# A graph layer on 8192 nodes: panels written out, the second result's y read ahead, statistics in PSUM, a region re-loaded as 16 transfers

**Profile.** One profiled execution on the slowest core, in us unless ns is written; L12 is line 12 of the kernel. 1 busy time (PEld: TensorE's weight loads), 2 busy tenths in 40 slices (PEclk: granted clock), 3 DMA queues, 4 the chain that ended last, 5 costly groups with the idle time before them and its releaser, 6 DMA issues.

```text
span 1862.6 us, 32900 instructions
## 1 busy us (share of the span) xinstructions
PE 1738.9 (93%) x8448; PEld 1494.0 (80%) x8448; DVE 1319.2 (71%) x2306; ACT 1306.5 (70%) x4152; POOL 1307.9 (70%) x1030
## 2 busy tenths in 40 slices
PE   4887999999999999999999999999999999999766
PEld 3666888878887888878888788878888788887655
DVE  6996777767776777767777677767777677776556
ACT  4666777767777777767777677767777677775333
POOL 3565777767777777767777677767777677775332
PEclk9999999999999999999999999999999999999789
DMA  9987998889898888979899798979988898998462
GB/s 267 290 243 198 266 257 231 258 229 251 234 270 241 218 258 249 271 195 269 239 268 237 223 269 231 260 212 267 242 251 257 214 257 243 261 265 224 122 174 80
DMA packets 308265, 441.87 MB, mean 237 GB/s; under 512 B 12384, under 2 KB 164192, under 8 KB 308064
## 3 DMA queue, kind: packets, MB, share of 16 engines
q1 hardware_dynamic: 291936, 423.14, 82.9%
q10 hardware_dynamic: 16128, 16.39, 2.8%
HBM read 422.97 MB, written 16.52 MB: 236 GB/s over the span
## 4 chain that ended last, share of the span: by engine, by line
PE 85%; DVE 7%; DMA 3%; issue 3%; SPq 1%; ACT 1%; ACTq 0%; DVEq 0%
PE out L443 12%; PE out L441 12%; PE out L442 11%; PE tr L359 11%; PE out2a L420 6%; PE out2a L423 6%; PE out2a L426 6%; PE out2b L420 6%; PE out2b L423 6%; PE out2b L426 6%; DMA squares<-in_adj 1%; DVE col_lo L797 1%; DMA acc<-y_rows 1%; PE proj L387 1%; DVE col_t L780 1%
## 5 line engine op out<-in xcount | busy, mean ns | idle before, releaser
L345 POOL TENSOR_TENSOR row_lo<-odd,row_hi 128x512 fp32r<-128x512 f32 x512 | 657.5, 1295 | 273.3 <-ACT row_hi L542 272.5
L345 POOL TENSOR_TENSOR row_lo<-even,row_hi 128x512 fp32r<-128x512 f32 x512 | 660.3, 1299 | 266.2 <-ACT row_hi L542 265.2
L553 ACT ACTIVATE col_hi<-tr 128x512 fp32r<-128x512 f32 x512 | 306.0, 598 | 424.0 <-PE tr L359 423.4
L359 PE MATMUL tr<-ident,even 128*128 128x128 f32 x2048 | 563.8, 276 | 35.6 <-issue 23.7
L797 DVE TENSOR_TENSOR col_lo<-col_t,col_hi 128x512 fp32r<-128x512 f32 x512 | 353.4, 690 | 223.2 <-ACT col_hi L553 223.2
L797 DVE TENSOR_TENSOR col_lo<-tr,col_hi 128x512 fp32r<-128x512 f32 x512 | 351.7, 687 | 208.8 <-ACT col_hi L553 186.2
L441 PE MATMUL out<-col_hi,h_hi 128*128 128x512 f32 x1024 | 451.6, 441 | 39.0 <-DVE col_lo L797 31.2
L359 PEld LDWEIGHTS tr<-ident,even 128*128 128x128 f32 x2048 | 411.1, 201 | 58.0 <-issue 36.3
L780 DVE STREAM_TRANSPOSE col_t<-squares 128x512 f32<-128x512 f32 x512 | 367.0, 717 | 95.8 <-DMA squares<-in_adj 59.3
L443 PE MATMUL out<-col_hi,h_lo 128*128 128x512 f32 x1024 | 409.8, 400 | 0.0
L442 PE MATMUL out<-col_lo,h_hi 128*128 128x512 f32 x1024 | 402.3, 393 | 0.0
(11 more groups left out here) (75 smaller groups left out, 1737.8 us busy)
## 6 DMA issues: line engine op xcount, KB each, us to landing
even<-in_adj SPq DMA_DIRECT2D x128, 1024.0 KB, 6.8
squares<-in_adj SPq DMA_DIRECT2D x256, 512.0 KB, 10.5
odd<-in_adj SPq DMA_DIRECT2D x128, 1024.0 KB, 13.2
rows<-in_x ACTq DMA_DIRECT2D x16, 256.0 KB, 3.3
hp_hi<-h_hi_rows SPq DMA_DIRECT2D x15, 256.0 KB, 12.9
hp_lo<-h_lo_rows SPq DMA_DIRECT2D x15, 256.0 KB, 12.3
y_rows<-rows ACTq DMA_DIRECT2D x15, 256.0 KB, 8.3
acc<-in_x SPq DMA_DIRECT2D x8, 256.0 KB, 9.7
```

The costliest lines, as they stand in the source:

```text
L345: nc.gpsimd.tensor_tensor(row_lo[:, k % RING, :], row_tile(k), row_hi[:, k % RING, :].bitcast(F32), ALU.subtract).then_inc(row_lo_done, 1)
L359: return nc.tensor.transpose(tr[k // 2 % 2][:, P * t:P * t + P], source.rearrange("p (k c) -> p c k", c=Q)[:, tile, :], ident[:, :])
L553: nc.scalar.activation(col_hi[:, slot, :], source, ACT.Copy, accum_out=colsum[:, Q * c + tile, half:half + 1]).then_inc(col_hi_done, 1)
```

**Starting point.**

| what | value |
|---|---|
| median of 3 runs | 1870.96 us (1869.05 to 1875.66) |
| profiled execution: time, span | 1864.42 us, 1862.6 us |
| granted TensorE clock, mean | 0.98 |
| busy: TensorE, its weight loads | 1738.9 us (93%), 1494.0 us (80%) |
| busy: VectorE, ScalarE, GpSimd | 1319.2, 1306.5, 1307.9 us (71, 70, 70%) |
| DMA | 441.87 MB, mean 237 GB/s |
| a block of 4 units between 250 and 380 us | 6.48 us |
| squares<-in_adj: transfers, size, us to landing | 256, 512 KB, 10.5 |
| even and odd<-in_adj: us to landing | 6.8 and 13.2 |

**Task.**

```python
h = jnp.maximum(_layernorm(x, axis=-1), 0.0)          # x is 8192 x 128, float32

def _message(X, A, W):
    deg = jnp.sum(A, axis=1, keepdims=True)
    A_norm = A / jnp.where(deg > 0, deg, 1.0)
    return A_norm @ X @ W

x = x + _message(h, adj, W_in) + _message(h, adj.T, W_out)   # adj is 8192 x 8192, float32
```

**Modification.** The loops over panels are written out. Layer norm's intermediate statistics move, most of them, from SBUF to PSUM, and its Newton step has one operation fewer. A region of squares is loaded by 16 transfers of a quarter of its rows each, in an order that alternates between partitions 0 to 63 and 64 to 127. In the last panel y is loaded two chunks ahead into the buffers of h's halves; a chunk is projected in a block's first unit and finished in its fourth; and one chunk fewer (11) is left to the end.

```diff
...
     FINISHED_IN = {2: 0, 4: 2, 5: 1, 6: 4, 7: 3, 8: 6, 9: 5, 10: 8, 11: 7, 12: 10, 13: 9, 14: 12, 15: 11}
-    TAIL = (11, 13, 15)
+    TAIL = (13, 15)
     FINISH_ORDER = list(FINISHED_IN.values()) + [13, 15, 14]
...
         out1_sb = sb("out1_sb", [P, BW])
-        mean_var = out1_sb[:, 0:2 * TILES].rearrange("p (t v) -> p t v", v=2)
-        var_eps = out1_sb[:, 2 * TILES:3 * TILES]
-        std = out1_sb[:, 3 * TILES:4 * TILES]
-        rstd = out1_sb[:, 4 * TILES:5 * TILES]
-        stats = out1_sb[:, 5 * TILES:5 * TILES + 12 * Q].rearrange("p (t v) -> p t v", v=6)
-        newton = out1_sb[:, 6 * TILES:6 * TILES + 4 * Q].rearrange("p (n t) -> p n t", n=2)
...
         col_t = [pb("col_t0"), pb("col_t1")]
+        mean_var = proj[:, 0:2 * TILES].rearrange("p (t v) -> p t v", v=2)
+        var_eps = out1_sb[:, 0:TILES]
+        std = out1_sb[:, TILES:2 * TILES]
+        rstd = proj[:, 4 * TILES:5 * TILES]
+        stats = proj[:, 5 * TILES:5 * TILES + 12 * Q].rearrange("p (t v) -> p t v", v=6)
+        newton = out1_sb[:, 2 * TILES:2 * TILES + 2 * Q]
+        newton_rstd = proj[:, 6 * TILES:6 * TILES + 2 * Q]
...
         y_stored = sem("y_stored")
-        y_loaded = [sem(f"y_loaded{n}") for n in range(5)]
+        y_loaded = [sem(f"y_loaded{n}") for n in range(4)]
         out_stored = sem("out_stored")
...
-            if not isinstance(value, int) or value > 0:
+            if value > 0:
                 eng.wait_ge(semaphore, value)
         def first_panel(p):
-            return isinstance(p, int) and p == 0
+            return p == 0
...
-        def chunk_tile(c):
+        def y_tile(c):
...
                 return even[:, 0, TAIL.index(c), :].rearrange("p (q d) -> p q d", d=D)
-            return x_sb[:, place(c):place(c) + Q, :]
+            return (hp_hi if plain(c) else hp_lo)[:, 0].bitcast(F32)
+        def out_tile(c):
+            return rows[:, :, :] if c == BLOCKS - 2 else x_sb[:, place(c):place(c) + Q, :]
...
                 first_col = REGION * QUAD_REGIONS[j]
-                for a in range(Q):
-                    quad = first_col + SPAN * a
-                    sp.dma_start(squares[S * a:S * a + S, j % BUFS].rearrange("p (q b) w -> p q b w", b=Q),
-                                 adj_squares[p][:, :, :, quad:quad + SPAN]).then_inc(squares_loaded[j % BUFS], 16)
+                for q in range(Q):
+                    for a in (0, 2, 1, 3):
+                        quad = first_col + SPAN * a
+                        sp.dma_start(squares[S * a:S * a + S, j % BUFS, Q * q:Q * q + Q],
+                                     adj_squares[p][:, q, :, quad:quad + SPAN]).then_inc(squares_loaded[j % BUFS], 16)
...
             load_hp(1, 1)
-            with sp.Fori(0, LAST // 2) as i:
-                load_pairs(2 * i + 1, 0)
-                load_pairs(2 * i + 2, 1)
+            for p in range(1, LAST):
+                load_pairs(p, (p + 1) % 2)
             load_pairs(LAST, None)
...
             split_units(0)
-            with pool.Fori(1, PANELS) as p:
+            for p in range(1, PANELS):
                 split_units(p)
...
                         project_panel(p - 1)
-                    if q == 2 and last and b in FINISHED_IN:
+                    if q == 0 and last and b in FINISHED_IN:
                         project_chunk(FINISHED_IN[b])
...
             multiply_units(0)
-            with pe.Fori(0, LAST // 2) as i:
-                multiply_units(2 * i + 1, 1, i + 1)
-                multiply_units(2 * i + 2, 0, i + 1)
+            for p in range(1, LAST):
+                multiply_units(p, p % 2, (p + 1) // 2)
             multiply_units(LAST, 1, PANELS // 2, last=True)
...
                     act.wait_ge(row_lo_done, UNITS * LAST + PAIR * (PAIRS - 2) + Q)
+                elif c >= 2:
+                    act.wait_ge(cols_added, FINISH_ORDER.index(c - 2) + 1)
                 else:
-                    act.wait_ge(cols_projected, FINISH_ORDER.index(c) + 1)
+                    act.wait_ge(row_used, UNITS * LAST)
                 act.wait_ge(y_stored, 16 * (LAST if block_of(c) == LAST - 1 else LAST - 1))
                 if plain(c):
-                    act.dma_start(flat(chunk_tile(c)), panel_rows(y_rows, block_of(c))).then_inc(y_sem(c), 16)
+                    act.dma_start(flat(y_tile(c)), panel_rows(y_rows, block_of(c))).then_inc(y_sem(c), 16)
                 else:
                     for a in range(Q):
-                        act.dma_start(chunk_tile(c)[S * a:S * a + S], quad_rows(y_rows, c, a)
+                        act.dma_start(y_tile(c)[S * a:S * a + S], quad_rows(y_rows, c, a)
                                       ).then_inc(y_sem(c), 16)
...
                 if plain(c):
-                    act.dma_start(panel_rows(out, block_of(c)), flat(chunk_tile(c))).then_inc(out_stored, 16)
+                    act.dma_start(panel_rows(out, block_of(c)), flat(out_tile(c))).then_inc(out_stored, 16)
                 else:
                     for a in range(Q):
-                        act.dma_start(quad_rows(out, c, a), chunk_tile(c)[S * a:S * a + S]).then_inc(out_stored, 16)
+                        act.dma_start(quad_rows(out, c, a), out_tile(c)[S * a:S * a + S]).then_inc(out_stored, 16)
...
                     if last:
+                        if b == 0 and q == 2:
+                            load_y(0)
+                            load_y(1)
                         if b - 1 in FINISHED_IN and q == 1:
-                            load_y(FINISHED_IN[b - 1])
-                        if b - 2 in FINISHED_IN and q == 2:
-                            store_out(FINISHED_IN[b - 2])
-                        if b == BLOCKS - 1 and q == 3:
+                            store_out(FINISHED_IN[b - 1])
+                            if FINISHED_IN[b - 1] + 2 < BLOCKS - 3:
+                                load_y(FINISHED_IN[b - 1] + 2)
+                        if b == BLOCKS - 1 and q == 2:
                             for c in TAIL:
...
             split_units(0, 0)
-            with act.Fori(0, LAST // 2) as i:
-                split_units(2 * i + 1, 1)
-                split_units(2 * i + 2, 0)
+            for p in range(1, LAST):
+                split_units(p, p % 2)
             split_units(LAST, 1, last=True)
             copy_out1(LAST)
-            store_out(FINISHED_IN[BLOCKS - 2])
+            store_out(FINISHED_IN[BLOCKS - 1])
             for c in TAIL:
...
-            STATS, NORM = 2 * Q + 2 * Q, 5
+            STATS, NORM = 2 * Q + 2 * Q, 4
             def tiles_of(j):
...
-                a, b = newton[:, 0, :], newton[:, 1, :]
                 if step == 0:
...
                     dve.wait_ge(norm_step, NORM * j + step)
+                r = rstd[:, tiles_of(j)]
                 if step == 1:
-                    op = nc.vector.tensor_tensor(a, rstd[:, tiles_of(j)], rstd[:, tiles_of(j)], ALU.mult)
+                    op = nc.vector.scalar_tensor_tensor(newton, var_eps[:, tiles_of(j)], -0.5, r, ALU.mult, ALU.mult)
                 if step == 2:
-                    op = nc.vector.tensor_tensor(b, a, var_eps[:, tiles_of(j)], ALU.mult)
+                    op = nc.vector.tensor_tensor(newton, newton, r, ALU.mult)
                 if step == 3:
-                    op = nc.vector.tensor_scalar(a, b, -0.5, 1.5, ALU.mult, ALU.add)
-                if step == 4:
-                    op = nc.vector.tensor_tensor(b, rstd[:, tiles_of(j)], a, ALU.mult)
+                    op = nc.vector.scalar_tensor_tensor(newton_rstd, newton, 1.5, r, ALU.add, ALU.mult)
                 op.then_inc(norm_step, 1)
...
                     last = nc.vector.tensor_scalar(x_sb[:, place(c) + q, :], x_sb[:, place(c) + q, :], mean_var[:, t, 0:1],
-                                                   newton[:, 1, t % (2 * Q):t % (2 * Q) + 1], ALU.subtract, ALU.mult)
+                                                   newton_rstd[:, t % (2 * Q):t % (2 * Q) + 1], ALU.subtract, ALU.mult)
                 last.then_inc(norm_done, 1)
...
-                if place in ("1a", "1b", "2a", "2b", "3a"):
-                    inverse(j, ("1a", "1b", "2a", "2b", "3a").index(place))
+                if place in ("1a", "1b", "2a", "2b"):
+                    inverse(j, ("1a", "1b", "2a", "2b").index(place))
                 if place == "3b":
...
                     dve.wait_ge(y_sem(c), 16 * moves_until(c))
-                tiles = chunk_tile(c)
+                y, tiles = y_tile(c), out_tile(c)
                 for q in range(Q):
...
                     last = nc.vector.scalar_tensor_tensor(tiles[:, q, :], bank[:, P * q:P * q + P],
-                                                          col_rdeg[:, t:t + 1], tiles[:, q, :], ALU.mult, ALU.add)
+                                                          col_rdeg[:, t:t + 1], y[:, q, :], ALU.mult, ALU.add)
                 last.then_inc(cols_added, 1)
...
                 if k % REGION_UNITS == 1:
```

(18 more changed lines are left out.)

**After the run.** Change in run time: -4.5%.

The kernel after takes 1786.85 us (median of four runs, 1786.04 to 1788.52), the one before 1871.89 us (median of four, 1869.05 to 1875.66). The ratio is 0.9546, 95% interval 0.9527 to 0.9565: 85.0 us faster, where 78 were forecast.

What follows compares the result with a forecast made beforehand. TensorE was taken to bound the kernel between the first and last panel, VectorE to be the last panel's new limit. 24 + 8 + 43 + 2 + 1 = 78 us off 1871 gave 1793 us, range 1768 to 1822 (8 in 10).

Steps and rivals of the forecast that it cites:

- The loop: Two-panel loop between first and last panel: six returns each stop TensorE, 23.7 us together; written out, 24 us go.
- A wait of 10.0 us: TensorE's wait for its weight loads, placed where the loop is entered; 8 of the 10 us taken away.
- The last panel: Last panel: blocks go from 13.2 us to 9.3 us; 11 blocks give back about 43 us.
- VectorE as the new limit: Last panel after the change: VectorE's ordinary work 4.6 us, degrees to add 3.1, add 1.1; with waits 9.3 us a block.
- one chunk fewer at the end: Behind the last panel: one chunk fewer is left, which gives 2 us.
- the order and not y's landing: Last panel: projection waits for VectorE's add, done after the next block's fourth unit; the change has y in place before.
- The start: Start: one short VectorE operation fewer a pair and statistics in PSUM give 1 to 3 us, counted as 1.
- The finer re-load: Re-load of a region of squares: doesn't shorten TensorE's path, as TensorE was not behind VectorE's waits for squares.
- The rival: Every panel: 16 small transfers hold SyncE's queue, odd halves land late; if 100 us stayed, about 1893 us; slower 0.05.

**Why the prediction was right in sum, and where its steps were not.**

The kernel became 85.0 us faster, from 1871.9 to 1786.9 us, for two main reasons: the last panel no longer stops TensorE once a block (40.1 us with that part alone), and the loop over panels no longer stops it at each return (34.5 us with that part alone). The forecast was 1793 us, 78 us less. Its steps:

- The loop was said to cost its six stops, 23.7 us. The step is right in mechanism and mis-sized: with the panels written out alone the kernel took 1838.1 us, 34.5 less. Behind each stop of 4 us TensorE's products started 0.43 us apart in place of 0.23 for some 3.4 us, at half of the clock: 1.7 us lost a stop, 6 x (4.0 + 1.7) = 34 us. That was legible in the profile before, as a clock of 0.99 over a stretch in which TensorE was otherwise always busy, and 0.83 right behind a stop.
- A wait of 10.0 us was read as the entry of the loop, and 8 us of it taken away. That step was wrong: the wait is TensorE's first one, at the start of the kernel, for the first tile of adj; after the change it is 9.0 us. Both places lie in the first 230 us, and a list of waits has no times.
- The last panel was forecast at 9.3 us a block in place of 13.2, with VectorE as the new limit, 43 us, and 2 us for one chunk fewer at the end. Measured: 9.7 us a block, and 40.1 us with this part alone. TensorE's wait for the previous chunk fell from 38.8 us to 1.8, and VectorE was then busy 102.6 of 125 us (82%), against 73% in the steady part. The forecast's sum for VectorE was 4.6 us of ordinary work, 3.1 from the degrees' second operation to the add and 1.1 for the add, 8.8 with 0.66 us of ordinary work counted twice in the 3.1; over the ten measured blocks VectorE was busy 8.0 us a block. So the forecast had too much work and too few waits (0.5 us in place of 1.7), which nearly cancelled. ScalarE's queue is near to it: it issues five stores and five loads for each two chunks, and ScalarE stood 14.3 us on "issue" there, against 0.7 in before. The waits left on TensorE are spread over GpSimd's and VectorE's halves, 4 to 7 us each, so that VectorE alone is the limit was argued, not shown.
- That the order and not y's landing held the old panel was implied (y was said to be in place, the wait put on VectorE's turn). It holds: with y still read ahead, but projection and finish at their old units, the kernel took 1832.2 us, 45.3 above after, and no engine waited for y.
- Inside that gain sits the clock, which the forecast didn't name. Behind most of the old stops of 3 to 6 us the clock fell to half, 0.84 on average over 125 us; the same stretch of the new panel has 1.00. This also makes the old panel's length vary: the same code took 167.3 and 170.3 us at a mean clock of 0.86 and 0.87, and 178.6 and 179.3 us at 0.80, with 43 to 49 us of idle time on TensorE in all four.
- The start was counted at 1 us and gave 10.1, though the clock granted over the first 230 us fell from 0.99 to 0.94. The statistics in PSUM alone took 5.5 us off the kernel, 7.0 us by the first store of y. VectorE's short products with two SBUF operands take 1.0 to 1.2 us there in the median, and 0.14 us with one operand in PSUM: the count of operations was the wrong measure. The Trainium skill, "SBUF — State Buffer", section "Who interferes with whom", has it that a VectorE instruction with two SBUF inputs contends with a GpSimd one that reads SBUF, and the second blocks until the first is done. The trace agrees: a product of eight numbers a partition, started 0.26 us into GpSimd's operation of 1.29 us, took 1.05 us and ended with it, where the shortest took 0.17 us.
- The finer re-load was said to give nothing. In the steady panels that holds: with 4 transfers put back into the kernel after, the 14 panels took 1467.1 us against 1466.7. It does not hold at the start, which the forecast's wait list, from 230 us on, left out: there it is worth 5.0 us (1792.5 us in place of 1786.9 for the kernel). VectorE's waits for squares, at the start and behind panel 0, were 9.5 and 11.7 us with 4 transfers and 7.7 and 7.1 with 16. Alone on the kernel before it gave 18.5 us, more than its worth in the full change. Of the rest 2.8 us were shorter stops of the loop, and about 10 are left for the last panel. The clock goes with them: with that change alone the mean clock of an execution was 0.98 in three of four, where the kernel before had 0.970 to 0.977 in twelve. Why finer transfers leave the clock up isn't shown.
- The rival, that small transfers fill SyncE's queue and the odd halves land late, has nothing in the runs for it (its 5 us a region were an assumption): they landed in 7.8 us in place of 13.2.

The parts alone sum to 34.5 + 40.1 + 18.5 + 5.5 = 98.6 us where all together gave 85.0. The 13.6 us between are close to the 12.9 that the re-load gave more alone than in the full change. The terms too low (the loop by 10, the start by 9) and the terms too high (the loop's entry by 8, the last panel by 5) nearly cancelled, which made the sum better than its steps.

**What to carry to other kernels.**

Price a periodic stop of TensorE at its idle time plus what the clock loses behind it (here 4.0 and 1.7 us), and read the clock in a short window right behind the stop. Where TensorE consumes what VectorE makes in a fixed order of its own, check for each wait how far ahead in VectorE's program the awaited step stands; here a wait on a step two units ahead was a stop in every block, and an early load did not take it away. In this kernel short operations are priced by the place of their operands while GpSimd is at work, not by their size; and parts measured alone don't add up where two of them touch the same stops (98.6 us here in place of 85.0).

**What the runs showed of the hardware.**

- A return of the two-panel loop stopped TensorE for 4.0 us, ScalarE for 5.5 and VectorE for 5.6 at 381 us in before, in the records as "issue", for nothing that the trace shows. The same code written out had none of it in 1370 us. Why a return costs that was not tried.
- The steady products ran at one pace with the clock at 1.00 (1370 of 1370 us busy with the panels written out), and behind a single stop of 4.0 us the clock was at half for some 3.4 us.
- A VectorE operation on four numbers a partition ended as GpSimd's operation ended. These are lines of the timeline of VectorE and GpSimd after the change, in the last panel; with GpSimd idle (before, at 1742.48 us) the second of the two VectorE operations takes 0.16 us:

```profile
1688.77 1.29 POOL L352 TENSOR_TENSOR row_lo<-odd,row_hi 128x512 fp32r<-128x512 f32 x1 [0.18 <-ACT row_hi L550]
1688.91 1.18 DVE L715 TENSOR_SCALAR col_max<-coltotal 128x4 f32<-128x4 f32 x1
1690.02 1.29 POOL L352 TENSOR_TENSOR row_lo<-even,row_hi 128x512 fp32r<-128x512 f32 x1
1690.13 1.20 DVE L717 SCALAR_TENSOR_TENSOR col_safe<-coltotal,col_max 128x4 f32<-128x4 f32 x1
```

- The same bytes in finer transfers landed sooner, and so did the loads around them: with only that change the odd tiles took 7.7 us in place of 13.2, and VectorE waited for squares 3 times, 13.9 us in all, in the whole kernel. The issues of that kernel (KB each, us to landing):

```profile
even<-in_adj SPq DMA_DIRECT2D x128, 1024.0 KB, 6.6
squares<-in_adj SPq DMA_DIRECT2D x1024, 128.0 KB, 4.9
odd<-in_adj SPq DMA_DIRECT2D x128, 1024.0 KB, 7.7
```

Whether the finer cut or the alternation between the two halves of the partitions does it was not tried apart. The Trainium skill, "SBUF — State Buffer", section "Door 1: The DMA port swizzle", states that partitions 32 apart are on the same port and 64 apart on the other one of their pair; by that, four transfers in the order 0, 32, 64, 96 go two by two to one half of the ports and then to the other, and the alternation changes the half with each transfer. The landings agree with it and don't prove it.
